# Moving a row load, a score product and a loop in the attention stage of a two-stage block kernel

## The chip, the cores and the metric

The kernel runs on one core of a Trainium2 chip. The metric is the device time of one execution in microseconds (us), median of several runs. The engines named here are TensorE (PE in the rows; PEld is its weight load), VectorE (DVE), ScalarE (ACT), GpSimd (POOL) and SyncE (SP), which here only issues DMAs (SPq in the rows).

## The reference

The reference is one transformer block on x (2 batches of 2048 rows, 512 wide) with a gated cross attention and a gated feed-forward part. Cut to what matters:

```python
x = x + tanh(g_xattn) * xattn(layernorm(x), ctx, mask, ...)   # 16 heads of 32, 128 keys per batch
x = x + tanh(g_ffn)   * ffn(layernorm(x), ...)                # 512 -> 2048 -> 512, dequantised weights

def xattn(x, kv, padding_mask, ...):
    q = layer_norm(x) @ w_q                  # per head
    k, v = layer_norm(kv) @ w_kv
    attn = softmax(where(mask == 0, -1e9, q @ k.T * SCALE))
    return (attn @ v) @ w_proj + b_proj
def ffn(x, ...):
    return x + 0.5 * (silu(layer_norm(x) @ w1 + b1) @ w2 + b2)
```

All is computed in float32 quality: most products are made of a high and a low part of each factor, so that one product is three matmuls (`split_product`).

## The kernel before, in words

The attention stage comes first and takes the span from 0 to about 455 us, the feed-forward stage the rest. The change touches the attention stage alone.

Attention works on 8 chunks of 512 rows. A chunk has 4 units (one for each group of 4 heads), so there are 32 units (`UNITS`), and a software pipeline runs steps k = -8 to 37 on every engine: unit numbers in this text are absolute, "step k" is the step in which the scores of unit k are made. In step k the engines do, in their order:

- **TensorE** (`step` at L573): maxima products of unit k+1 (L504), queries of unit k+2 in two halves (L218 to L220 into `ps_qm`), transposes of rows of x (L552), weighted values of unit k-1 (L537, L541), the transpose of the maxima of unit k+1 (L512), and then the four score products of unit k (L522, here s0 to s3), each into one of two banks, `ps_s[j % 2]`. So s2 waits until ScalarE has read s0's bank twice (`p_f` L686 and `p_hi` L688), and s3 until it has read s1's. From unit 5 to 31 the output projection of an earlier row tile stands among them in two halves of six matmuls: s0, s1, first half, s2, second half, s3.
- **ScalarE**: q_hi of unit k+2 (L675), x transposed (L695, L698), the row of maxima of unit k+1 (L705, `max_row`), and the eight exponentials of unit k.
- **VectorE**: take the maxima of unit k+1 (L788), the residual sum (L833), q_lo of unit k+2 (L795). Then, in each step whose number is a multiple of 4, `row_stats` (L841): it waits until the 512 rows of chunk k/4+2 are in `x_in`. In the step after it `normalise_rows` (L857) reads them for the last time. Behind `row_stats` in the same step stand the inverse of the softmax sums, two `p_lo` and the normalised output.
- **GpSimd**: the row scales of that chunk (L1008 to L1020), low parts.
- **SyncE** (`step` at L391): a load of x where one is due, the residual rows of tile k-4 (L408), the store of tile k-6 (L420), four small DMAs that put the maxima of unit k+1 into `q_pack` (L431, `pack_maxima`), and twelve DMAs that put the parts of the queries of unit k+2 there (L444, `pack_queries`). `pack_queries` of unit k+2 waits for its q_hi and q_lo and for the four scores of unit k, which read the same buffer. The scores of unit k wait for both packings of unit k.

`x_in` is one buffer of 512 rows (1 MB). `load_x(i, c)` (L379) waits until chunk n-1 is normalised (`norm_ready`) and then loads chunk n = 2i+c. Before the change it is called for chunk 0 at the start, and then in the steps with k % 4 == 2, for chunk k//4+3, which is two steps before `row_stats` of that chunk. The last load (chunk 8) brings the first rows of the attention's result for the feed-forward stage.

All engines but SyncE run their steps through `every_step` (L350): steps -8 to 7 are written out, then a loop on the engine runs 8 steps twice (i = 1, 2; units 8 to 23), then the rest is written out. SyncE has all of its steps written out. The order of DMAs is that of SyncE's program.

Of the kernel before, what the change touches and what calls it, by code (L numbers as in the profile page):

```python
# [223 lines left out]
def attention(nc, env):  # L224
# [16 lines left out]
    B, D, KB, FB, TT, KEYS, NCHUNK, SCALE = (g(n) for n in ("B", "D", "KB", "FB", "TT", "KEYS", "NCHUNK", "SCALE"))  # L241
# [6 lines left out]
    UNITS = NCHUNK * KB  # L248
# [3 lines left out]
    FIRST, LAST = -2 * KB, UNITS + 6  # L252
    PACK = 3 * HEAD + 1

    with ExitStack() as scope:  # L255
# [82 lines left out]
        def real(i, k, n):  # L338

            return not isinstance(i, int) or 0 <= PER * i + k < n  # L340
# [36 lines left out]
        @block.sync  # L377
        def _(sp):
            def load_x(i, c):  # L379

                if real(i, KB * c, UNITS + KB):
                    n = 2 * i + c
                    source = x_chunks[c % 2, i + c // 2, :, :, :] if real(i, KB * c, UNITS) else x1_chunks[0, 0, :, :, :]
                    if not real(i, KB * c, UNITS):
                        for stored in x1_stored:
                            sp.wait_ge(stored, 16 * TT // 2)
                    sp.lower_val(source.offset * 4)
                    after(sp, norm_ready, TT * n)
                    sp.dma_start(x_in[:, :, :], source).then_inc(x_loaded, 16)

            def step(i, k):  # L391
                if isinstance(i, int) and PER * i + k == UNITS - 2:
                    sp.wait_ge(q_done, UNITS)
                    g("load_w1")(sp, 0)
                if k == FIRST:
                    load_x(i, 0)
                if k % KB == 2:
                    load_x(i, k // KB + 3)
                tile = k - 4
                if isinstance(i, int) and PER * i + tile == 0:  # L400
                    sp.wait_ge(wq_lo_ready, 2)
                    sp.wait_ge(wp_lo_ready, 1)
                if real(i, tile, UNITS):
                    c, t = tile // KB, tile % KB
                    source = x_tiles[c % 2, i + c // 2, t, :, :]
                    sp.lower_val(source.offset * 4)
                    after(sp, x1_ready, PER * i + tile - 1)
                    sp.dma_start(x_res[t % 2][:, :], source).then_inc(res_loaded[t % 2], 16)  # L408
                if isinstance(i, int) and PER * i + k == UNITS:
                    sp.wait_ge(s_done, HG * UNITS)  # L410
                    sp.wait_ge(p_lo_dve, HG // 2 * UNITS)
                    sp.wait_ge(p_lo_pool, HG // 2 * UNITS)
                    g("load_w2")(sp, 0)
                tile = k - 6
                if real(i, tile, UNITS):
                    c, t = tile // KB, tile % KB
                    target = x1_tiles[c % 2, i + c // 2, t, :, :]
                    sp.lower_val(target.offset * 4)
                    after(sp, x1_ready, PER * i + tile + 1)
                    sp.dma_start(target, x1_out[t % 2][:, :]).then_inc(x1_stored[t % 2], 16)  # L420
                if real(i, k + 1, UNITS):
                    pack_maxima(i, k + 1)
                if real(i, k + 2, UNITS):
                    pack_queries(i, k + 2)

            def pack_maxima(i, k):
                v = PER * i + k
                sp.lower_val(v + 1)
                after(sp, max_row_ready, v + 1)
                for j in range(HG):  # L430
                    sp.dma_start(q_pack[k % 2][3 * HEAD:PACK, j, :].bitcast(F32),  # L431
                                 max_row[k % 2][j:j + 1, :].bitcast(F32)).then_inc(max_packed[k % 2], 16)

            def pack_queries(i, k):

                v = PER * i + k
                sp.lower_val(v + 1)
                sp.lower_val(HG * (v - 1))
                after(sp, q_hi_ready, v + 1)
                after(sp, q_lo_ready, v + 1)  # L440
                after(sp, s_done, HG * (v - 1))
                for n, part in enumerate((q_hi, q_lo, q_hi)):
                    for j in range(HG):
                        sp.dma_start(q_pack[k % 2][head_rows(n), j, :].bitcast(F32), part[k % 2][head_rows(j), :].bitcast(F32)  # L444
                                     ).then_inc(q_packed[k % 2], 16)

            def pack_keys():

                sp.wait_ge(k_top_ready, 1)
                for j in range(HG):  # L450
                    at = head_rows(j)
                    sp.dma_start(k_hi[at, :, :, j, :].bitcast(F32), k_top[at, :, :].bitcast(F32).rearrange("p m (b k) -> p m b k", b=B)
                                 ).then_inc(k_hi_loaded, 16)
                    for n in range(2):
                        sp.dma_start(k_pack[head_rows(n), j, :, :].bitcast(F32), k_top[at, :, :].bitcast(F32)
                                     ).then_inc(k_pack_loaded, 16)
                sp.wait_ge(k_rest_ready, 1)
                for j in range(HG):
                    sp.dma_start(k_pack[head_rows(2), j, :, :].bitcast(F32), k_rest[head_rows(j), :, :].bitcast(F32)
                                 ).then_inc(k_pack_loaded, 16)  # L460

            def load_context():
                sp.dma_start(ctx_sb[:, :, :], ctx.rearrange("b p d -> p b d")).then_inc(ctx_loaded, 16)
                load_vectors(sp, range(0, 5))

            def load_weights():
                w_kv = g("w_kv").rearrange("(k p) n -> p k n", p=P)
                sp.dma_start(wkv[:, :, 0:D], w_kv[:, :, 0:D]).then_inc(wk_loaded, 16)
                sp.dma_start(wq_raw[:, :, :], g("w_q").rearrange("(k p) n -> p k n", p=P)).then_inc(wq_loaded, 16)
                sp.dma_start(wkv[:, :, D:2 * D], w_kv[:, :, D:2 * D]).then_inc(wv_loaded, 16)  # L470
                sp.dma_start(wp_raw[:, :, :], g("w_proj").rearrange("(k p) n -> p k n", p=P)).then_inc(wp_loaded, 16)
                sp.dma_start(bp_rows[:, :], g("b_proj").partition_broadcast(P)).then_inc(bias_loaded, 16)
                sp.dma_start(b2_rows[:, :], g("fc2_bias").partition_broadcast(P)).then_inc(bias_loaded, 16)

            setup = {-8: load_context, -7: load_weights, -3: pack_keys}
            for k in range(FIRST, LAST):
                if k in setup:
                    setup[k]()
                step(0, k)

        @block.tensor
        def _(pe):
# [90 lines left out]
            def step(i, k):  # L573


                first, second = range(KB // 2), range(KB // 2, KB)
                if real(i, k + 1, UNITS):
                    scores_for_max(i, k + 1, (0, 1))
                if real(i, k + 2, UNITS):
                    queries(i, k + 2, first)  # L580
                if real(i, k + 1, UNITS):
                    scores_for_max(i, k + 1, (2, 3))
                if real(i, k + 2, UNITS):
                    queries(i, k + 2, second)
                if real(i, k + AHEAD, UNITS + KB):
                    turn_x(i, k + AHEAD)
                if real(i, k - 1, UNITS):
                    weighted_values(i, k - 1)
                if real(i, k + 1, UNITS):
                    turn_maxima(i, k + 1)  # L590
                if real(i, k, UNITS):
                    scores(i, k, 0)
                    scores(i, k, 1)
                if real(i, k - 5, UNITS) and not real(i, k - 5 + KB, UNITS):
                    if k % 2:
                        for blocks in (first, second):
                            project(i, k - 5, blocks)
                            project(i, k - 4, blocks)
                    return
                if real(i, k - 5, UNITS):  # L600
                    project(i, k - 5, first)
                if real(i, k, UNITS):
                    scores(i, k, 2)
                if real(i, k - 5, UNITS):
                    project(i, k - 5, second)
                if real(i, k, UNITS):
                    scores(i, k, 3)

            def turn_context():

# [787 lines left out]
```

## Time and profile before

| what | value |
|---|---|
| median of 3 runs | 1187.6 us (1187.03 to 1188.36) |
| the profiled execution: its own time | 1187.03 us |
| its span (first to last instruction) | 1185.2 us |
| mean granted TensorE clock | 0.978 of full speed |
| TensorE matmul busy | 93% of the span |
| VectorE, ScalarE, GpSimd busy | 54%, 33%, 29% |
| TensorE busy from 143 to 234 us | 85.05 of 91 us |

The page gives busy time over the whole span, and TensorE looks full everywhere. But a busy TensorE includes time at a lowered clock, and SyncE, whose instructions only issue DMAs, isn't in the list at all. The timeline is the view that shows it. In the rows further down a line of the timeline reads: start in us, duration in us, engine, source line, operation, output<-input with partitions and elements, how many instructions were merged in it, and in brackets the idle time ahead of it with what ended that.

### The profile page before, as it was taken

To read this page: it belongs to the slowest core of one execution; us is meant where nothing else is said; L and a number is where in the kernel's file an instruction comes from. 1 tells how busy PE (TensorE), PEld (TensorE's weight loads), DVE (VectorE), ACT (ScalarE), POOL (GpSimd) and SP (SyncE) were. 2 spreads that over 40 slices of the span, in tenths; PEclk is the share of its full clock that TensorE was granted. 3 is DMA by queue.
4 is the path that set the end of the run, shared out by engine and by line. 5 is a ranking of instruction groups with operands and counts; after the bars stand their busy time and mean duration, and the time that the engine had idled before them with its cause. 6 is when DMAs were issued, how large, how long until landed. Compare 5 with 4: busy or idle time off the path is not lost.

```text
span 1185.2 us, 15791 instructions
## 1 busy us (share of the span) xinstructions
PE 1099.8 (93%) x5433; PEld 846.1 (71%) x5433; DVE 638.3 (54%) x1039; ACT 390.2 (33%) x614; POOL 341.6 (29%) x344
## 2 busy tenths in 40 slices
PE   4687999999999748999999999999999999999998
PEld 3455666666666536888888888888888888888887
DVE  6777787777887637775235235335335335334312
ACT  3457667566766622331121111111111111111110
POOL 4445566565675433102102102102012012012000
PEclk9889999999999989999999999999999999999999
DMA  7534445545444467900000100100200200200000
GB/s 253 134 77 114 133 117 145 146 117 148 123 141 120 110 195 253 286 1 37 35 1 36 36 1 20 53 1 0 71 0 0 71 0 1 71 1 1 36 1 36
DMA packets 56571, 92.45 MB, mean 78 GB/s; under 512 B 12952, under 2 KB 14144, under 8 KB 56000
## 3 DMA queue, kind: packets, MB, share of 16 engines
q1 hardware_dynamic: 55752, 91.54, 26.0%
q8 instruction: 34, 0.56, 0.2%
q10 hardware_dynamic: 760, 0.14, 0.1%
q14 instruction: 25, 0.20, 0.1%
HBM read 47.34 MB, written 16.78 MB: 54 GB/s over the span
## 4 chain that ended last, share of the span: by engine, by line
PE 60%; DVE 1%; issue 0%; ACT 0%; DVEq 0%
PE ps_y L220 10%; PE ps_y L219 10%; PE ps_y L218 10%; PE ps_z L1216 10%; PE ps_z L1218 10%; PE ps_z L1217 10%; PE ps_h L1230 1%; DVE x L1299 0%; DVE w_lo L176 0%; DVE w_f L170 0%; ACT w_hi L161 0%; DVE y_hi L1276 0%; ACT y_f L1251 0%; DVEq L47 0%; DVE y_lo L1278 0%
## 5 line engine op out<-in xcount | busy, mean ns | idle before, releaser
L1276 DVE CAST y_hi<-y_f 128x512 fp32r<-128x512 f32 x128 | 62.5, 489 | 390.7 <-ACT y_f L1251 390.7
L1251 ACT ACTIVATE y_f<-ps_y,cols 128x512 f32<-128x512 f32 x128 | 88.1, 689 | 551.7 <-PE ps_y L220 551.7
L218 PE MATMUL ps_y<-xt_hi,w_hi 128*128 128x512 f32 x512 | 202.8, 396 | 2.2 <-PEq L255 2.2
L1216 PE MATMUL ps_z<-w_hi,y_hi 128*128 128x512 f32 x512 | 202.6, 396 | 1.4 <-DVE w_lo L176 1.4
L220 PE MATMUL ps_y<-xt_hi,w_lo 128*128 128x512 f32 x512 | 203.9, 398 | 0.0
L219 PE MATMUL ps_y<-xt_lo,w_hi 128*128 128x512 f32 x512 | 203.5, 397 | 0.0
L1218 PE MATMUL ps_z<-w_hi,y_lo 128*128 128x512 f32 x512 | 200.1, 391 | 0.0
L1217 PE MATMUL ps_z<-w_lo,y_hi 128*128 128x512 f32 x512 | 199.8, 390 | 0.0
L218 PEld LDWEIGHTS ps_y<-xt_hi,w_hi 128*128 128x128 f32 x512 | 96.6, 189 | 25.5 <-issue 2.6
L219 PEld LDWEIGHTS ps_y<-xt_lo,w_hi 128*128 128x128 f32 x512 | 97.0, 190 | 22.8
L220 PEld LDWEIGHTS ps_y<-xt_hi,w_lo 128*128 128x128 f32 x512 | 96.6, 189 | 22.6
L1216 PEld LDWEIGHTS ps_z<-w_hi,y_hi 128*128 128x128 f32 x512 | 96.2, 188 | 22.1 <-DVE w_lo L176 1.9
L1217 PEld LDWEIGHTS ps_z<-w_lo,y_hi 128*128 128x128 f32 x512 | 96.3, 188 | 20.7
L1218 PEld LDWEIGHTS ps_z<-w_hi,y_lo 128*128 128x128 f32 x512 | 96.1, 188 | 21.0
L998 POOL TENSOR_TENSOR p_lo<-p_f,p_hi 128x512 f16<-128x512 f32 x64 | 78.7, 1240 | 71.1 <-ACT p_hi L688 70.8
L1278 DVE TENSOR_TENSOR y_lo<-y_f,y_hi 128x512 fp32r<-128x512 f32 x128 | 96.4, 753 | 4.4
L686 ACT ACTIVATE p_f<-ps_s,fill_col 128x512 f32<-128x512 f32 x128 | 86.5, 676 | 24.6 <-PE ps_s L522 24.5
L788 DVE TENSOR_REDUCE maxima<-ps_max 128x4 f32<-128x512 f32 x128 | 81.9, 680 | 10.1 <-PE ps_max L504 9.9
L688 ACT ACTIVATE p_hi<-ps_s,fill_col 128x512 f16<-128x512 f32 x128 | 85.6, 669 | 0.0
L522 PE MATMUL ps_s<-q_pack,k_pack 97*128 97x512 f32 x128 | 52.8, 453 | 30.2 <-issue 19.0
L1354 POOL TENSOR_TENSOR ln_a<-x_mean_var,eps 128x4 f32<-128x4 f32 x7 | 1.5, 216 | 271.4 <-DVE x_mean_var L1321 271.4
L989 POOL TENSOR_TENSOR xt_lo<-xt_f,xt_hi 128x512 fp32r<-128x512 f32 x36 | 46.7, 1298 | 82.9 <-ACT xt_f L698 79.9
(161 smaller groups left out, 1592.6 us busy)
## 6 DMA issues: line engine op xcount, KB each, us to landing
q_pack<-q_hi SPq DMA_DIRECT2D x256, 64.0 KB, 2.0
x_in<-in_x SPq DMA_DIRECT2D x8, 1024.0 KB, 6.3
q_pack<-q_lo SPq DMA_DIRECT2D x128, 64.0 KB, 2.0
x_res<-in_x SPq DMA_DIRECT2D x32, 256.0 KB, 3.2
x_dram<-x_out SPq DMA_DIRECT2D x32, 256.0 KB, 3.3
q_raw<-in_L_ffn_fc_q SPq DMA_DIRECT2D x8, 1024.0 KB, 15.2
s_raw<-in_L_ffn_fc_scales SPq DMA_DIRECT2D x8, 1024.0 KB, 16.9
x_in<-x_dram SPq DMA_DIRECT2D x4, 1024.0 KB, 5.5
```

Of the source, the lines that this page charges most:

```text
L218: nc.tensor.matmul(out, s_hi, m_hi, start=(k == 0), stop=False)
L219: nc.tensor.matmul(out, s_hi, m_lo, start=False, stop=False)
L220: last = nc.tensor.matmul(out, s_lo, m_hi, start=False, stop=(k == n - 1))
L686: nc.scalar.activation(p_f[j][:, :], ps_s[j % 2][:, :], ACT.Exp, bias=fill_col[:, b:b + 1]).then_inc(p_f_ready, 1)
L688: nc.scalar.activation(p_hi[j][:, :], ps_s[j % 2][:, :], ACT.Exp, bias=fill_col[:, b:b + 1]).then_inc(p_hi_ready, 1)
L788: nc.vector.reduce_max(maxima[k % 2][:, t, :], ps_max[t % 2][:, :].rearrange("p (j n) -> p j n", j=HG), AX.X).then_inc(max_taken, 1)
L998: nc.gpsimd.tensor_tensor(p_lo[j][:, :], p_f[j][:, :], p_hi[j][:, :], ALU.subtract).then_inc(p_lo_pool, 1)
L1216: nc.tensor.matmul(ps_z[t][:, :], hi, w2_hi[:, f, :], start=(f == 0), stop=False)
L1217: nc.tensor.matmul(ps_z[t][:, :], hi, w2_lo[:, f, :], start=False, stop=False)
L1218: last = nc.tensor.matmul(ps_z[t][:, :], lo, w2_hi[:, f, :], start=False, stop=(f == FB - 1))
L1251: nc.scalar.activation(y_f[f % 2][:, :], ps_y[f % 2][:, :], ACT.Silu, bias=b1_c[:, f:f + 1]).then_inc(y_f_ready, 1)
L1278: nc.vector.tensor_tensor(y_lo[f % 4][:, :], y_f[f % 2][:, :], y_hi[f % 4][:, :].bitcast(F32), ALU.subtract).then_inc(y_lo_ready, 1)
```

## The change

Three edits, all in the attention stage. SyncE calls `load_x` in the steps with k % 4 == 0, for chunk k//4+2, instead of in those with k % 4 == 2 for chunk k//4+3. SyncE runs its steps through `every_step` as the other engines do, so units 8 to 23 are a loop of 8 steps run twice. TensorE issues the last score product, s3, right behind s2, ahead of the second half of the projection.

```diff
@@ SyncE, step @@
-                if k == FIRST:
-                    load_x(i, 0)
-                if k % KB == 2:
-                    load_x(i, k // KB + 3)
+                if k % KB == 0:
+                    load_x(i, k // KB + 2)
@@ SyncE @@
-            setup = {-8: load_context, -7: load_weights, -3: pack_keys}
-            for k in range(FIRST, LAST):
-                if k in setup:
-                    setup[k]()
-                step(0, k)
+            every_step(sp, step, {-8: load_context, -7: load_weights, -3: pack_keys})
@@ TensorE, step @@
                 if real(i, k, UNITS):
                     scores(i, k, 2)
+                    scores(i, k, 3)
                 if real(i, k - 5, UNITS):
                     project(i, k - 5, second)
-                if real(i, k, UNITS):
-                    scores(i, k, 3)
```

On SyncE, step 4 of the kernel before, from the queries of unit 5 on (`q_pack1` is the buffer of odd units; x_res0 is the first instruction of step 4):

```order
L444 DMA q_pack1<-q_hi1 32x512 [waits s_done,q_lo_ready,q_hi_ready]
L444 DMA q_pack1<-q_hi1 32x512 x3
L444 DMA q_pack1<-q_lo1 32x512 x4
L444 DMA q_pack1<-q_hi1 32x512 x4
L408 DMA x_res0<-in_x 128x512 [waits wp_lo_ready,wq_lo_ready]
```

The same place now:

```order
L442 DMA q_pack1<-q_hi1 32x512 [waits s_done,q_lo_ready,q_hi_ready]
L442 DMA q_pack1<-q_hi1 32x512 x3
L442 DMA q_pack1<-q_lo1 32x512 x4
L442 DMA q_pack1<-q_hi1 32x512 x4
L389 DMA x_in<-in_x 128x4x512 [waits norm_ready]
L406 DMA x_res0<-in_x 128x512 [waits wp_lo_ready,wq_lo_ready]
```

The 1 MB load of chunk 3 now stands behind the twelve DMAs of unit 5, at the head of step 4; it stood at the head of step 2. In the loop, where the next one stands, there are register instructions beside it (step 8, with the first of the maxima of unit 9):

```order
L389 DMA x_in<-in_x 128x4x512 [waits norm_ready]
L404 ISA
L406 DMA x_res0<-in_x 128x512 [waits x1_ready]
L416 ISA
L418 DMA x1_dram<-x1_out0 128x512 [waits x1_ready]
L426 REGISTER_ALU
L429 DMA q_pack1<-max_row1 1x16x32 [waits max_row_ready]
```

The instructions named ISA and REGISTER_ALU set addresses and wait values and aren't in the program before.

On TensorE, unit 5 before, from s2 to the maxima products of the next step (`ps_s0` and `ps_s1` are the two score banks):

```order
L522 MATMUL ps_s0<-q_pack1,k_pack 128x512
L218 MATMUL ps_xp<-wp_hi,o_hi0 128x512
L219 MATMUL ps_xp<-wp_lo,o_hi0 128x512
L220 MATMUL ps_xp<-wp_hi,o_lo0 128x512
L218 MATMUL ps_xp<-wp_hi,o_hi0 128x512
L219 MATMUL ps_xp<-wp_lo,o_hi0 128x512
L220 MATMUL ps_xp<-wp_hi,o_lo0 128x512
L522 MATMUL ps_s1<-q_pack1,k_pack 128x512
L504 MATMUL ps_max0<-k_hi,q_hi1 128x512
```

And now:

```order
L516 MATMUL ps_s0<-q_pack1,k_pack 128x512
L516 MATMUL ps_s1<-q_pack1,k_pack 128x512
L218 MATMUL ps_xp<-wp_hi,o_hi0 128x512
L219 MATMUL ps_xp<-wp_lo,o_hi0 128x512
L220 MATMUL ps_xp<-wp_hi,o_lo0 128x512
L218 MATMUL ps_xp<-wp_hi,o_hi0 128x512
L219 MATMUL ps_xp<-wp_lo,o_hi0 128x512
L220 MATMUL ps_xp<-wp_hi,o_lo0 128x512
L498 MATMUL ps_max0<-k_hi,q_hi1 128x512
```

s3 (into `ps_s1`) has no matmuls between it and s2 any more; the six of the projection stand behind it.

## Rows read from the trace of the kernel before

**Rows 1.** Timeline of SyncE, from the load in step 22 to step 24
```profile
322.34 0.52 SPq L389 DMA_DIRECT2D x_in<-x_dram  x1
...
334.43 0.58 SPq L408 DMA_DIRECT2D x_res<-in_x  x1
...
335.55 2.42 SPq L431 DMA_DIRECT2D q_pack<-max_row  x4
338.08 3.40 SPq L444 DMA_DIRECT2D q_pack<-q_hi  x4
...
344.05 2.49 SPq L444 DMA_DIRECT2D q_pack<-q_hi  x4
346.59 0.58 SPq L408 DMA_DIRECT2D x_res<-in_x  x1
```

**Rows 2.** Timeline of VectorE, row statistics in steps 0, 4, 8, 24, then maxima
```profile
64.02 2.46 DVE L841 BATCH_NORM_STATS2 x_stats<-x_in 128x6 f32<-128x512 f32 x4
...
108.38 2.46 DVE L841 BATCH_NORM_STATS2 x_stats<-x_in 128x6 f32<-128x512 f32 x4
...
154.05 2.47 DVE L841 BATCH_NORM_STATS2 x_stats<-x_in 128x6 f32<-128x512 f32 x4
...
340.33 2.46 DVE L841 BATCH_NORM_STATS2 x_stats<-x_in 128x6 f32<-128x512 f32 x4
...
346.64 1.27 DVE L788 TENSOR_REDUCE maxima<-ps_max 128x4 f32<-128x512 f32 x2
```

**Rows 3.** Timeline, start of the units: maxima row 0, SyncE, VectorE, TensorE
```profile
56.95 0.56 ACT L705 CAST max_row<-ps_max 4x512 fp32r<-4x512 f32 x1
57.60 2.48 SPq L431 DMA_DIRECT2D q_pack<-max_row  x4
...
67.73 0.59 SPq L431 DMA_DIRECT2D q_pack<-max_row  x1
...
68.83 1.29 DVE L788 TENSOR_REDUCE maxima<-ps_max 128x4 f32<-128x512 f32 x2 [0.58 <-PE ps_max L504]
...
71.51 1.05 PE L504 MATMUL ps_max<-k_hi,q_hi 128*128 128x512 f32 x2
```

**Rows 4.** Timeline of ScalarE, rows of maxima of units 4, 8, 10, 11, 12
```profile
98.58 0.57 ACT L705 CAST max_row<-ps_max 4x512 fp32r<-4x512 f32 x1 [0.65 <-PE ps_max L512]
...
144.92 0.58 ACT L705 CAST max_row<-ps_max 4x512 fp32r<-4x512 f32 x1 [0.65 <-PE ps_max L512]
...
166.28 0.58 ACT L705 CAST max_row<-ps_max 4x512 fp32r<-4x512 f32 x1 [0.73 <-PE ps_max L512]
178.88 0.58 ACT L705 CAST max_row<-ps_max 4x512 fp32r<-4x512 f32 x1 [0.57 <-PE ps_max L512]
189.22 0.57 ACT L705 CAST max_row<-ps_max 4x512 fp32r<-4x512 f32 x1 [0.73 <-PE ps_max L512]
```

**Rows 5.** One tile's answer for x_in: issue of the load to its landing
```profile
DMA to landing us min/median/max: 5.4/6.3/8.4
```

**Rows 6.** Timeline of TensorE: s2, s3 of units 2 and 24
```profile
90.33 0.49 PE L522 MATMUL ps_s<-q_pack,k_pack 97*128 97x512 f32 x1 [1.35 <-ACT p_hi L688]
91.47 0.50 PE L522 MATMUL ps_s<-q_pack,k_pack 97*128 97x512 f32 x1 [0.65 <-ACT p_hi L688]
...
333.20 0.50 PE L522 MATMUL ps_s<-q_pack,k_pack 97*128 97x512 f32 x1
...
334.92 0.40 PE L522 MATMUL ps_s<-q_pack,k_pack 97*128 97x512 f32 x1
335.15 0.63 PE L504 MATMUL ps_max<-k_hi,q_hi 128*128 128x512 f32 x2
```

**Rows 7.** Timeline of TensorE: a wait ahead of the scores of unit 16
```profile
239.75 0.47 PE L522 MATMUL ps_s<-q_pack,k_pack 97*128 97x512 f32 x1 [2.85 <-issue]
```

**Rows 8.** Windows (length; busy PE, PEld, DVE, ACT, POOL; granted clock; DMA)
```profile
242.00:244.00 2.00, 2.00 (x6) 1.52 (x6) 1.53 (x3) 1.93 (x4) 0.00 (x0) 0.50 0.64 137
```

**Rows 9.** Timeline of SyncE, first weight load of the feed-forward stage
```profile
415.79 0.58 SPq L182 DMA_DIRECT2D q_raw<-in_L_ffn_fc_q  x1
```

## The prediction

> **What bounds the kernel now.** I read the busy times first and then the timeline, engine by engine, over the attention stage; the feed-forward stage, which has two thirds of the span, isn't touched by any edit and is taken as it is. TensorE looks like the bound of attention (85.05 us busy in a window of 91, in the table). The timeline of SyncE, which the page's busy list leaves out, tells another thing: its instructions stand end to end. From the residual load of step 23 to that of step 24 it goes 12.2 us (334.43 to 346.59), in a sequence of 18 DMAs of which four take 2.42 us, so about 0.62 us each, and nothing in it is a wait of note [rows 1]. One group of four took 3.40 us there where its neighbour took 2.49, so a step without such a hitch costs 12.2 - 0.9 = 11.2 us, and one with the 1 MB load 0.6 more.
>
> TensorE needs less for a step where nothing stops it: from the row of maxima of unit 11 to that of unit 12 it goes 10.3 us (178.88 to 189.22) [rows 4]. So SyncE falls behind the other engines until they run out of packed queries, as at 239.75, where TensorE had waited 2.85 us for them [rows 7]. Over five chunks, from the statistics of step 4 to those of step 24, the two bounds together make 232.0 us, 46.4 a chunk (108.38 to 340.33) [rows 2]. How far SyncE is behind can be read for step 24: VectorE begins the statistics of that step at 340.33 [rows 2], while SyncE gets to its first instruction of it at 346.59 [rows 1]. That is harmless only because the load which those statistics read was issued two steps earlier, at 322.34 [rows 1]: 18 us before use, and a load lands 5.4 to 8.4 us after issue, at the median 6.3 [rows 5].
>
> **The load, the main term.** After the change the load of chunk k/4+2 is SyncE's first instruction of step k, and `row_stats` of the same step waits for it. I work out when SyncE can get there at best. Ahead of it stand the maxima of unit k (4 DMAs) and the queries of unit k+1 (12). At the start, where SyncE has no arrears, the row of maxima of unit 0 begins at 56.95, its packing at 57.60, and step 0 of SyncE at 67.73 [rows 3]: 10.8 us behind the row of maxima. The queries of unit k+1 also wait for the four scores of unit k-1; I allow 0.3 us for that, an estimate between nothing and the 0.6 by which s3 comes earlier in the new order (below): 11.1 us. The load lands 6.3 later, at 17.4 us behind the row of maxima of unit k.
>
> Before, the statistics of step 8 began 9.1 us behind the row of maxima of unit 8 (144.92 [rows 4], 154.05 [rows 2]). So VectorE comes to a load that is still 8 us away, even with SyncE on time. Behind that wait, on VectorE, stand the inverse of the sums, two p_lo, the output and then the maxima of unit k+2; statistics to maxima take 6.3 us (340.33 to 346.64) [rows 2], and TensorE, whose queue is in order, can't pass the second pair of its maxima products before that. It had no slack there: the same spacing, statistics to the next but one row of maxima, is 12.2 us (154.05 to 166.28) [rows 2, 4].
>
> A cycle of four steps, from statistics to statistics, then is: 12.2 to the row of maxima of unit k+2; 12.6 to that of unit k+3 (166.28 to 178.88), in which VectorE's normalising of rows decides; 10.3 + 0.9 to that of unit k+4 (the 0.9 is the score product, below); 17.4 to the landing. That is 53.4. To this I add 1.5 for the clock. TensorE stands idle for some 7 us in each cycle. After its 2.85 us wait at 239.75 [rows 7] the granted clock was 0.50, that is 1.2 GHz, in 242 to 244 us [rows 8]; some 3 us of work at that level instead of 2.4 GHz lose 1.5. Sum 54.9 a cycle against 46.4, 8.5 more.
>
> The first cycle: in step 0 the load is issued at 67.7 and lands at 74.0, 10.0 after the statistics now begin (64.02 [rows 2]). VectorE had 0.6 us of idle time before its next maxima at 68.83, and TensorE came to need the first two of them only at 71.51 [rows 3], 2 us after they were there: 7.5 us get through. The row of maxima of unit 4 moves from 98.58 [rows 4] to 106.1, step 4 of SyncE begins at 117.0 (with 10.8, since no projection stands there yet), the load lands at 123.3. Five cycles of 54.9 put the statistics of step 24 at 397.8, 57.5 later than now.
>
> The end of the stage: from those statistics to the first weight load, SyncE's mark in step 30, it is 75.5 us now (340.33 [rows 2] to 415.79 [rows 9]), at SyncE's pace. After the change SyncE has idled and starts level: 15.6 to the packing of the maxima of unit 26, 12.3 to that of 27, three steps of 11.2, 10.1 for the last maxima and queries, and about 1.5 for hitches: 73.1, so 2.4 are given back. From that load on everything hangs on SyncE as now. **Sum for the load and the score product: 57.5 - 2.4 = 55 us.**
>
> **The score product.** s3 waits for ScalarE's second pass over s1's bank. Units 1 to 4 have no projection and so already stand in the new order: there s3 comes 1.14 us behind s2 (90.33, 91.47) [rows 6]. In unit 24 it comes 1.72 behind it, with six matmuls between, and the next step begins 1.95 behind s2 (333.20, 334.92, 335.15) [rows 6]. In the new order s3 starts at 1.14, and the six matmuls, 0.23 apart, come after it: the next step begins some 2.8 behind s2, so 0.9 later (bounds: 0, if ScalarE were faster in the new order, and 1.14). In 27 units that would be 24 us if TensorE bounded them all. But it decides only where neither VectorE nor SyncE does, by the cycle above in one of four steps: 0.9 x 5 = 4.5 us, within the 55. What it gives, an earlier end of the four scores by 0.6, is in the 0.3 us above; in the last steps SyncE at 11.2 and TensorE at 11.2 are level.
>
> **The loop.** Each step in it gets about three register instructions on SyncE. The attention stage shows none on SyncE, so I bound them by the nearest rows: TensorE, ScalarE and VectorE work in the loop with such waits, and a unit there takes the same 10.3 us that it takes at best [rows 4], so nothing is one end; as much as one DMA issue, 0.62 us a step [rows 1], is the other. I take 0.1 a step, nearer to the row of the same kind. It counts only between a row of maxima and the load, so under 1 us in all, up to 3 by the upper bound. The hitches of 0.9 us [rows 1] may come less often or more; one on each path to a load would be 0.9 x 6 = 5, and none would take 1.5 off. `norm_ready`, on which the load waits, is given three steps' work before it is asked for in the new place, so that wait goes; nothing then hangs on it.
>
> The sum is 1185.2 + 55 = 1240 of span; the execution lay 1.8 above its span (1187.03 to 1185.2), and the median of the runs 0.6 above that execution: **1243 us**.
>
> One price that a page states: the Trainium skill (DMA: Bandwidth & Descriptors, on the anatomy of one DMA, for those issued by GpSimd) has about 2.0 us plus the bytes by 436 KB a microsecond, which is an estimate of 4.4 us for this load; by it each landing would be 1.9 earlier and the result about 13 us lower, 1230. The nine loads of this kernel, issued by SyncE, took 5.4 or more.
>
> **The rivals.**
>
> *The load stays hidden (0.08).* If SyncE came to step k at least 6.3 us ahead of VectorE's statistics, the main term would vanish. The cycle would be the present 46.4 with TensorE's 0.9 in two of its steps less what SyncE's hitches overlap: 0 to 1.5 a cycle, 1188 to 1195 us. For it speaks that the load still stands ahead of its reader in program order; against it that SyncE is 6.3 us behind at step 24 (346.59 to 340.33) [rows 1, 2] and at best 2 behind at step 4 and later, since 11.1 is more than 9.1. The Trainium skill (Trainium Kernel Development and Optimization, best practices) would have DMA and compute overlap by double buffering, and here the issue ahead of the reader would seem to do for that.
>
> *Faster (0.06).* The 1 MB load now goes ahead of the maxima packing in steps 2, 6, 10 and so on, and in unit 16 TensorE waited 2.85 us for packed data [rows 7] with the clock loss of 1.5 behind it. At a step where TensorE is held by VectorE anyway that collision is free. If the late landing cost VectorE less than 1 us, and the loop took SyncE's hitches away (0.9 a chunk, six chunks [rows 1]), 4.4 + 5 = 9 us would be won: 1178. It decides from the same point, SyncE 5.3 us or more ahead.
>
> *The clock falls in most units (0.14).* The idle of 0.9 us ahead of s3, each unit, may be enough to lower the granted clock. It would cost 1.5 in one or two steps of each cycle and in five of the last seven units, 15 to 22 us on top: about 1262. For it: one 2.85 us wait did that [rows 7, 8]. Against it: the new gap is a third of that, and six matmuls stand on either side of s2 and s3.
>
> *The changed places do nothing (0.02):* s3 bound by something else and the load early; 1187.6.
>
> **How the numbers follow.** The forecast has 0.70. Its own range: landing at 5.4 instead of 6.3 in seven loads takes 6 off, no clock loss 8, the score product at nothing 5: about 1224 with all of them. Landing at 8.4 adds 15 and a hitch on each path 5: 1263. To hold 8 in 10 it takes in the clock rival: 1220 to 1266. A measurement of this kernel tells about 0.2% from no change. Faster has the 0.06, same 0.02 and a part of the first rival, 0.04 in all, slower 0.90.
>
> **What would show it.** In the profile after: VectorE's L841 waits for the DMA of x_in seven times, some 8 us each (10 the first time); TensorE's maxima products wait for VectorE as long; statistics stand 54 to 55 us apart and the SyncE timeline has idle time ahead of the maxima packings; in units 5 to 31 s3 stands 1.14 behind s2. The feed-forward stage keeps its length. It would be wrong if the statistics didn't wait, or if the cycle were under 50: then SyncE had more lead than the rows say. If s3 stood further back than 1.14, or the granted clock fell in units far from a load, the third rival would be at work.

## The result and the profile after

The changed kernel takes 1244.7 us (median of 3 runs, 1244.65 to 1246.11) against 1187.6: 4.8% slower, ratio 1.0484 with a 95% interval of 1.046 to 1.0508. A second measurement, beside other kernels in a later job, gave 1248.7 against 1189.7, ratio 1.0494 (1.0473 to 1.0514). 1243 was forecast, in a range of 1220 to 1266.

The profiled execution has a span of 1244.7 us, 59.5 more than before. All of it stands in the attention stage: the feed-forward stage's first product begins at 515.4 instead of 456.2 and the rest of the span has 729.3 us against 729.0.

The sums of waits by pair in the profile after (engine, line, what it waited for; us in total, times, the longest):

```profile
DVE x_stats L834 <- DMA x_in<-in_x: 50.7, 6, 9.0
DVE x_stats L834 <- DMA x_in<-x_dram: 8.5, 1, 8.5
PE ps_max L498 <- DVE maxima L781: 55.3, 11, 8.2
PE ps_s L516 <- ACT p_hi L681: 27.5, 36, 2.3
```

Before, VectorE never waited for this load. Now it does so seven times, 59.2 us in all, and the second pair of maxima products on TensorE waits for VectorE nearly as long. 59.2 us of wait and 59.5 us of span lie close together, but that isn't yet the proof: the kernel before lost time of its own to SyncE's pace, and part of the waits stands in its place. The experiments separate them.

One cycle of the timeline after, all engines, from the load of step 12 to the statistics of step 16. It answers to [rows 2] and [rows 4]; L834 is the statistics, L698 the row of maxima, L781 the maxima, L498 their products:

```profile
228.34 0.58 ACT L698 CAST max_row<-ps_max 4x512 fp32r<-4x512 f32 x1 [0.57 <-PE ps_max L506]
229.05 0.41 SPq L389 DMA_DIRECT2D x_in<-in_x  x1
234.99 1.29 DVE L834 BATCH_NORM_STATS2 x_stats<-x_in 128x6 f32<-128x512 f32 x2 [7.74 <-DMA x_in<-in_x]
241.22 1.27 DVE L781 TENSOR_REDUCE maxima<-ps_max 128x4 f32<-128x512 f32 x2
241.94 1.39 PE L498 MATMUL ps_max<-k_hi,q_hi 128*128 128x512 f32 x2 [6.95 <-DVE maxima L781]
249.06 0.58 ACT L698 CAST max_row<-ps_max 4x512 fp32r<-4x512 f32 x1 [0.82 <-PE ps_max L506]
260.23 0.58 ACT L698 CAST max_row<-ps_max 4x512 fp32r<-4x512 f32 x1 [0.57 <-PE ps_max L506]
271.49 0.58 ACT L698 CAST max_row<-ps_max 4x512 fp32r<-4x512 f32 x1 [0.73 <-PE ps_max L506]
284.36 0.40 SPq L389 DMA_DIRECT2D x_in<-in_x  x1
290.56 1.88 DVE L834 BATCH_NORM_STATS2 x_stats<-x_in 128x6 f32<-128x512 f32 x3 [8.98 <-DMA x_in<-in_x]
```

The reader sees the load leave at 229.05 and VectorE, which had been idle for 7.74 us, begin at 234.99. Its maxima come 6.2 later, the same 6.3 as in [rows 2], and TensorE goes on 0.7 behind them after 6.95 idle. The statistics stand 55.6 apart here, on average 55.2 over five cycles (125.41 to 401.37), where they stood 46.4 apart.

SyncE has idle time now. Its timeline behind that load:

```profile
229.65 0.38 SPq L406 DMA_DIRECT2D x_res<-in_x  x1
...
236.93 2.49 SPq L442 DMA_DIRECT2D q_pack<-q_lo  x4
239.46 0.74 SPq L442 DMA_DIRECT2D q_pack<-q_hi  x1
...
243.57 0.36 SPq L418 DMA_DIRECT2D x_dram<-x_out  x1
249.66 2.43 SPq L429 DMA_DIRECT2D q_pack<-max_row  x4
```

From 243.9 to 249.66 it waits for the row of maxima, which hangs on VectorE's late maxima. In [rows 1] it stood end to end. So the queue that makes the load late is itself held up by the load, once in each cycle, and can't use that time to get ahead.

The granted clock behind the wait (windows; columns as in [rows 8]):

```profile
242.00:244.00 2.00, 2.00 (x5) 1.40 (x6) 2.00 (x4) 0.00 (x0) 1.92 (x4) 0.50 0.27 66
244.00:246.00 2.00, 2.00 (x7) 1.51 (x6) 0.28 (x1) 0.07 (x1) 1.89 (x2) 0.50 0.93 237
```

TensorE works at the lower level, 0.50 or 1.2 GHz, in these 4 us after its 6.95 us idle. The window of 240 to 242 us, in which it was still idle, has 0.50 already, and that of 246 to 248 us 0.80.

### The profile page after: what moved, and what is told of

Its sections match the earlier page's. It is cut to its first block, busy times and chain, and to the rows that moved or that the text cites. A ratio compares the mean times of both kernels' runs of the same rounds, so it can differ in the third digit from the quotient of the medians.

```text
span 1244.7 us, 15876 instructions
## 1 busy us (share of the span) xinstructions
PE 1112.7 (89%) x5433; PEld 851.2 (68%) x5433; DVE 631.7 (51%) x1039; ACT 388.1 (31%) x614; POOL 338.4 (27%) x344
## 4 chain that ended last, share of the span: by engine, by line
PE 58%; DVE 0%; issue 0%; ACT 0%; DVEq 0%
PE ps_y L220 10%; PE ps_y L219 10%; PE ps_y L218 9%; PE ps_z L1209 9%; PE ps_z L1211 9%; PE ps_z L1210 9%; PE ps_h L1223 1%; DVE x L1292 0%; DVE w_lo L176 0%; DVE w_f L170 0%; ACT w_hi L161 0%; DVE y_hi L1269 0%; ACT y_f L1244 0%; DVEq L47 0%; DVE y_lo L1271 0%
## 5 line engine op out<-in xcount | busy, mean ns | idle before, releaser
L498 PE MATMUL ps_max<-k_hi,q_hi 128*128 128x512 f32 x128 | 49.5, 463 | 56.8 <-DVE maxima L781 55.3
L991 POOL TENSOR_TENSOR p_lo<-p_f,p_hi 128x512 f16<-128x512 f32 x64 | 75.3, 1192 | 63.8 <-ACT p_hi L681 63.8
L781 DVE TENSOR_REDUCE maxima<-ps_max 128x4 f32<-128x512 f32 x128 | 82.1, 682 | 20.0 <-PE ps_max L498 20.0
L516 PE MATMUL ps_s<-q_pack,k_pack 97*128 97x512 f32 x128 | 55.8, 479 | 37.3 <-ACT p_hi L681 27.5
```

Of the source, the lines that this page charges most:

```text
L781: nc.vector.reduce_max(maxima[k % 2][:, t, :], ps_max[t % 2][:, :].rearrange("p (j n) -> p j n", j=HG), AX.X).then_inc(max_taken, 1)
L991: nc.gpsimd.tensor_tensor(p_lo[j][:, :], p_f[j][:, :], p_hi[j][:, :], ALU.subtract).then_inc(p_lo_pool, 1)
```

## The experiments

Ratios are to the kernel before, measured in the same job; its median was 1187.6 to 1189.9 us in the four jobs, so medians of different jobs can differ by 2 us without a reason in the kernel. "Row to load" is the time from the row of maxima of unit k to the load of step k on SyncE, "cycle" the mean spacing of the statistics over steps 4 to 24. after_again and load_loop_again are second timings of the changed kernel and of load_loop, side by side.

| kernel | median us | ratio (95% interval) | cycle us | waits of the statistics |
|---|---|---|---|---|
| before | 1187.6 | 1 | 46.4 | none |
| after | 1244.7 | 1.0484 (1.046 to 1.0508) | 55.2 | 59.2 in 7 |
| load_only | 1250.1 | 1.0518 (1.0486 to 1.055) | 55.9 | 74.2 in 7 |
| s3_only | 1187.9 | 0.9991 (0.9976 to 1.0006) | 47.2 | none |
| load_s3 | 1246.9 | 1.0482 (1.0445 to 1.0519) | 55.6 | 59.9 in 7 |
| load_loop | 1249.8 | 1.0516 (1.048 to 1.0552) | 55.9 | 75.0 in 7 |
| after_again | 1248.7 | 1.0494 (1.0473 to 1.0514) | 55.4 | 60.9 in 7 |
| load_loop_again | 1250.6 | 1.0522 (1.0496 to 1.0547) | 56.0 | 72.9 in 7 |
| act_load | 1189.6 | 1.0000 (0.9983 to 1.0017) | 46.9 | 3.5 in 5 |
| load_step3 | 1189.5 | 1.0002 (0.9984 to 1.002) | 46.6 | 5.0 in 4 |
| load_ahead_q | 1190.1 | 1.0009 (0.9996 to 1.0022) | 47.2 | 8.9 in 6 |
| after_one_max | 1242.0 | 1.0431 (1.0391 to 1.047) | 55.0 | 56.7 in 7 |
| one_max | 1171.5 | 0.9839 (0.9811 to 0.9868) | 44.5 | none |
| one_max_w1 | 1165.1 | 0.9794 (0.9773 to 0.9814) | 44.5 | none |

### Each edit by itself

The load alone:

```diff
 # kernel before
-                if k == FIRST:
-                    load_x(i, 0)
-                if k % KB == 2:
-                    load_x(i, k // KB + 3)
+                if k % KB == 0:
+                    load_x(i, k // KB + 2)
```

> The kernel before with the load moved to the steps with k % 4 == 0, and nothing else. Theory 1 (the late landing is the cost): VectorE's row statistics wait for the load seven times, 7 to 8 us each, spacing of the statistics 54 to 55 us; the score product is not there, which takes 0.9 us off one step in each cycle, but the scores then end 0.6 later ahead of the packing on SyncE. Time 1239 to 1244 us, at least 50 of the 57 us. Theory 2 (the score product in 27 units, or the loop's register instructions, carry it): under 1215 us here.

It took 1250.1 us, 6 above the upper end of that. Its ratio of 1.0518 is not below the 1.0484 of the whole change, so the load carries all of the loss; theory 2 is out. If anything it lies above the changed kernel (the intervals overlap), which no theory expected.

The score product alone:

```diff
 # kernel before
                     scores(i, k, 2)
+                    scores(i, k, 3)
                 if real(i, k - 5, UNITS):
                     project(i, k - 5, second)
-                if real(i, k, UNITS):
-                    scores(i, k, 3)
```

> The kernel before with s3 right behind s2, and nothing else. Theory 1: in 27 units s3 stands 1.14 us behind s2 and the next step begins 0.9 later, but SyncE's pace of 11.2 to 12.2 us a step hides most of it: 1188 to 1194 us. Theory 2 (TensorE bounds each unit): 0.9 x 27 = 24 us, 1212 us. Theory 3 (the small idle time lowers the granted clock in most units): over 1215 us.

1187.9 against 1189.9 in the same job: no difference that can be measured. Theory 1 had 1188 to 1194; theories 2 and 3 are out. The wait itself is as forecast. TensorE's timeline in unit 24 of this kernel, which answers to [rows 6]:

```profile
335.81 0.50 PE L522 MATMUL ps_s<-q_pack,k_pack 97*128 97x512 f32 x1
336.95 0.50 PE L522 MATMUL ps_s<-q_pack,k_pack 97*128 97x512 f32 x1 [0.64 <-ACT p_hi L687]
338.67 0.61 PE L504 MATMUL ps_max<-k_hi,q_hi 128*128 128x512 f32 x2
```

s3 stands 1.14 behind s2 and the next step begins 2.86 behind s2, where it was 1.95: 0.9 us in each such unit, as worked out. A unit then takes 11.2 us on TensorE, and 27 units would make 24 us. What sets that off are other waits of TensorE that become shorter, and SyncE's pace. Their sums in the window of 110 to 420 us, this kernel:

```profile
PE ps_s L522 <- ACT p_hi L687: 18.1, 27, 1.3
PE ps_max L504 <- DVE maxima L787: 5.8, 7, 1.0
PE ps_s L522 <- issue: 4.0, 2, 2.7
```

and before:

```profile
PE ps_max L504 <- DVE maxima L788: 11.5, 8, 1.9
PE ps_s L522 <- issue: 8.2, 4, 2.9
PE ps_s L522 <- ACT p_hi L688: 2.0, 2, 1.3
```

16 us more of waits for ScalarE, 10 us less of the two others; the granted clock of that window was 0.99 instead of 0.98. SyncE waited 3.4 us in all in that window before and 0.8 us here: its issues fill it in both kernels, and they set the end.

The two pairs that leave one edit out of the change. First the loop left out:

```diff
 # kernel after
-            every_step(sp, step, {-8: load_context, -7: load_weights, -3: pack_keys})
+            setup = {-8: load_context, -7: load_weights, -3: pack_keys}
+            for k in range(FIRST, LAST):
+                if k in setup:
+                    setup[k]()
+                step(0, k)
```

> The changed kernel with SyncE's steps written out again instead of looped: load and score product stay. Theory 1: the loop costs under 1 us, up to 3: 1241 to 1245 us. Theory 2: the loop's register and address instructions delay SyncE ahead of each load: 5 us or more below the changed kernel's 1244.7, so under 1240 us. In the changed kernel SyncE reached the load 11.6 to 13.1 us behind the row of maxima, where 11.1 was forecast; if the loop is the reason, that falls to 11.1 here.

1246.9, 2 us above theory 1 and far from theory 2. The ratio is 1.0482 (1.0445 to 1.0519) against 1.0484 and 1.0494 of the changed kernel: the loop does nothing that can be measured. Row to load stayed at 11.0 to 12.8 us from step 4 on, so the loop isn't why it is longer than the 11.1 of the forecast.

Then the score product left out (the same edit as s3_only, backwards):

> The changed kernel with the score product s3 back behind the second half of the projection. Theory 1: 0.9 us less in one step of each of five cycles and nothing in the step whose maxima lead to the load: 1239 to 1243 us. Theory 2 (the score product counts in every unit): 1244.7 - 24 = 1221 us.

1249.8, not 1239 to 1243 and not 1221: both theories missed. With the load late, the new place of the score product doesn't cost 4.5 us, as the prediction had it; if anything it gives some. The two kernels side by side:

> The changed kernel once more, beside the next one on the same chip. 1243 to 1248 us.

> The changed kernel with s3 back behind the second half of the projection, timed against the changed kernel in the same job. Theory A (what the first four runs suggest: the moved score product saves time once the load is late): 3 to 5 us slower than the changed kernel. Theory B (as predicted, it costs 4.5 us there): 4 to 5 us faster. Theory C: within 1.5 us of it.

1248.7 for the changed kernel and 1250.6 without the score product: ratios 1.0494 (1.0473 to 1.0514) and 1.0522 (1.0496 to 1.0547). Theory B is out. Between A and C the runs don't decide. Within a job, the kernel without the new place was 1.9 us slower here, and 3.2 us slower in the pair load_only and load_s3, which differ in this edit alone; the intervals of the ratios overlap in both.

Why it costs nothing can be read. Without the new place of the score product most units of a cycle are 10.3 us apart, with it 11.2. But SyncE has 11.2 us of issue for each. The rows of maxima of units 10, 11 and 12 and the load of step 12 in load_loop:

```profile
194.76 0.58 ACT L699 CAST max_row<-ps_max 4x512 fp32r<-4x512 f32 x1 [1.06 <-PE ps_max L506]
205.02 0.58 ACT L699 CAST max_row<-ps_max 4x512 fp32r<-4x512 f32 x1 [0.57 <-PE ps_max L506]
215.37 0.58 ACT L699 CAST max_row<-ps_max 4x512 fp32r<-4x512 f32 x1 [0.73 <-PE ps_max L506]
...
231.10 0.41 SPq L389 DMA_DIRECT2D x_in<-in_x  x1
```

The load stands 15.7 us behind its row of maxima here, and 12.7 to 15.7 from step 4 on; in the changed kernel it is 11.3 to 13.1. What TensorE gains ahead of the load, SyncE's arrears take back: from the row of maxima of unit k+2 to the load of step k+4 it is 34.3 to 36.9 us in load_loop (mean of five cycles 35.9) and 34.3 to 36.3 (mean 35.3) in the changed kernel. The sums of SyncE's waits in load_loop (110 to 420 us) show where it had time to spare. The first two stand behind each late load; elsewhere it waited 5.3 us in all:

```profile
SPq L429 <- ACT max_row L699: 36.1, 7, 7.8
SPq L406 <- DVE x_out L827: 10.3, 5, 2.3
SPq L47 <- PE ps_s L516: 5.3, 7, 0.9
```

### Why the load is late

Is it the place in SyncE's queue, or the step? ScalarE issues the load in this kernel, at the head of the same step; the score product and the loop stay as changed:

```diff
 # kernel after; load_x is defined on both engines, steps below 0 stay on SyncE
@@ SyncE @@
-                if k % KB == 0:
+                if k < 0 and k % KB == 0:
                     load_x(i, k // KB + 2)
@@ ScalarE @@
             def step(i, k):
+                if k >= 0 and k % KB == 0:
+                    load_x(i, k // KB + 2)
                 if real(i, k + 2, UNITS):
                     take_queries(i, k + 2)
```

> The changed kernel, but from step 0 on the load of x is issued by ScalarE at the head of the same step, not by SyncE behind its packing DMAs. Theory 1 (what makes the load late is its place in SyncE's queue): ScalarE begins its step some 3 us ahead of VectorE's statistics, so they wait some 3 us instead of 8; the cycle falls from 55.2 to 48 to 50 us, time 1203 to 1215 us. Theory 2 (the transfer itself is slow at this place, or any load in the same step as its reader costs the same): 1235 us or more.

1189.6, ratio 1.0000: the whole loss is gone. The two other edits are both in this kernel, so together they cost nothing where the load is in time. The mechanism of theory 1 holds, its size was wrong: ScalarE came to the load 5.8 to 7.1 us ahead of the statistics and not 3.

```profile
337.84 0.39 ACTq L674 DMA_DIRECT2D x_in<-x_dram  x1
344.10 2.47 DVE L848 BATCH_NORM_STATS2 x_stats<-x_in 128x6 f32<-128x512 f32 x4 [0.89 <-DMA x_in<-x_dram]
```

The statistics wait 0.89 us here (step 24), 8.50 in the changed kernel. The Trainium skill (Trainium Kernel Development and Optimization, Key Constraints) says that DMAs issued from different engines share the same DMA engines, and that issuing from several saves only the sequencer's issue time. On the first point the trace agrees: the transfer itself took no less from ScalarE (median 6.2 us from issue to landing, 5.9 in the changed kernel). What was saved is more than the load's own issue of 0.4 us. The load no longer stands in one queue behind the packings and behind what these wait for: from its row of maxima to the load it was 0.7 us in step 0 and 4.3 to 4.9 from step 4 on, not 11.3 to 13.1.

Then the distance by itself, in the kernel before:

```diff
 # kernel before
-                if k % KB == 2:
+                if k % KB == 3:
                     load_x(i, k // KB + 3)
```

> The kernel before with the load one step later (k % 4 == 3, chunk k//4+3), one step ahead of its reader. Theory 1 (a threshold: nothing is lost while SyncE gets to the load some 6 us ahead of the statistics): in the trace of before SyncE begins those steps 5.6 to 8.7 us ahead, so waits of 0 to 1 us, 1188 to 1194 us. Theory 2 (lead and time are proportional, two steps cost 57): 1205 to 1220 us.

1189.5, ratio 1.0002. The loads left 5.5 to 7.9 us ahead of the statistics, which waited 5.0 us in four times, 3.6 at the longest. One of the two steps costs nothing, the other all 57 us: theory 2, by which lead and time are proportional, is out.

And the twelve DMAs that lie between:

```diff
 # load_s3
-                if k % KB == 0:
+                if k < 0 and k % KB == 0:
                     load_x(i, k // KB + 2)
                 ...
                 if real(i, k + 1, UNITS):
                     pack_maxima(i, k + 1)
+                if k >= -1 and k % KB == 3:
+                    load_x(i, k // KB + 3)
                 if real(i, k + 2, UNITS):
                     pack_queries(i, k + 2)
```

> The changed kernel with SyncE's steps written out, and the load moved up by the twelve DMAs of the queries alone: behind the maxima of unit k, ahead of the queries of unit k+1. Theory 1 (the load is late because it stands behind that packing, which itself waits for the scores of unit k-1): it goes out some 3 us behind the row of maxima instead of 12, lands at the statistics or up to 1 us late: 1188 to 1195 us. Theory 2 (any place in the last step ahead of the reader is too late for SyncE): over 1210 us.

1190.1, ratio 1.0009. Row to load fell from 12 us to 3.0 to 4.6. The statistics waited 8.9 us in six times, 2.2 at the longest where up to 1 was expected, and even that shows in no time:

```profile
DVE x_stats L840 <- DMA x_in<-in_x: 8.0, 5, 2.2
DVE x_stats L840 <- DMA x_in<-x_dram: 0.9, 1, 0.9
```

So the load was late because of the packing of one unit's queries ahead of it, and of nothing farther ahead.

### SyncE's issue as the bound

The four DMAs of a row of maxima made one, in the kernel before and in the changed one:

```diff
-                for j in range(HG):
-                    sp.dma_start(q_pack[k % 2][3 * HEAD:PACK, j, :].bitcast(F32),
-                                 max_row[k % 2][j:j + 1, :].bitcast(F32)).then_inc(max_packed[k % 2], 16)
+                sp.dma_start(q_pack[k % 2][3 * HEAD:PACK, :, :].bitcast(F32),
+                             max_row[k % 2][:, :].bitcast(F32)).then_inc(max_packed[k % 2], 16)
 # and waits on max_packed count 16 for a unit instead of 64
```

> The kernel before with the four DMAs of a row of maxima made one. It takes 1.8 us of issue off each step of SyncE. Theory 1 (SyncE's issue is the bound of the attention stage before): a step goes from 11.7 to the 10.3 of TensorE where VectorE doesn't bound it, and the last maxima go out some 8 us earlier: 1165 to 1178 us. Theory 2 (TensorE is the bound, as its busy time has it): within 3 us of before.

1171.5, ratio 0.9839. So SyncE's issue bounds the stage before, as theory 1 has it. The cycle falls from 46.4 to 44.5 us, though, by 1.9 us only, while 1.9 us less of issue in each of four steps would be 7.5: the other engines' own 44.5 stands close behind. SyncE now begins to wait for scores, 38.9 us in 27 times in the window of 48 to 420 us, where it was 1.9 before:

```profile
SPq L47 <- PE ps_s L521: 38.9, 27, 2.7
```

> The changed kernel with the four DMAs of a row of maxima made one. Theory 1 (the load waits behind SyncE's issue): each load is issued 1.9 us earlier behind its row of maxima, and SyncE needs two packings less by 1.9 in each cycle: statistics wait some 6 us instead of 8, cycle 52 to 53.5 us, time 1222 to 1234 us. Theory 2 (only the transfer matters): 1240 to 1246 us.

1242.0, ratio 1.0431 (1.0391 to 1.047) against 1.0484 and 1.0494: some 6 us better than the changed kernel, with intervals that just touch one another, where 11 to 22 were forecast. The time lies in the range of theory 2, but act_load and load_ahead_q have shown that the transfer isn't the cost. The statistics still wait 56.7 us. The reason is in SyncE's waits of that kernel (48 to 420 us):

```profile
SPq L428 <- ACT max_row L697: 50.6, 9, 10.7
SPq L47 <- PE ps_s L515: 39.2, 25, 2.4
```

The time saved ahead of the queries is waited out at their head, for the scores of unit k-1 (25 times, 1.6 us on average; 3.7 us in all in the changed kernel). The load stood 11.2 to 12.3 us behind its row of maxima from step 4 on, hardly less than in the changed kernel. So the chain that decides when the load leaves is: scores of unit k-1, twelve DMAs of queries, load. The maxima packing lies beside the scores. Only at step 0, where no scores are waited for, was row to load shorter by nearly the full amount, 9.0 instead of 10.6.

### A kernel faster than both

In one_max TensorE still waited 5.06 us ahead of the last scores, because their maxima go out behind 2 MB of weights (the load of [rows 9]):

```diff
 # one_max
-                if isinstance(i, int) and PER * i + k == UNITS - 2:     # ahead of everything in the step
-                    sp.wait_ge(q_done, UNITS)
-                    g("load_w1")(sp, 0)
                 ...
                 if real(i, k + 1, UNITS):
                     pack_maxima(i, k + 1)
+                if isinstance(i, int) and PER * i + k == UNITS - 2:
+                    sp.wait_ge(q_done, UNITS)
+                    g("load_w1")(sp, 0)
```

> The kernel with one DMA for a row of maxima, and the first weight load of the feed-forward stage (2 MB in two DMAs) issued behind the last row of maxima instead of ahead of it. With one_max TensorE waited 5.1 us ahead of the last scores, since the maxima landed behind those 2 MB. Theory 1: these 5 us go, 1164 to 1168 us. Theory 2 (the weights are on the path of what follows): 1170 to 1173 us as one_max.

1165.1, ratio 0.9794 (0.9773 to 0.9814): 2.1% faster than the kernel before (the interval reaches from 1.9 to 2.3%) and 6.7% faster than the changed one in the same job. The last scores in one_max:

```profile
410.39 1.19 PE L521 MATMUL ps_s<-q_pack,k_pack 97*128 97x512 f32 x2 [5.06 <-issue]
```

and here:

```profile
406.54 0.77 PE L521 MATMUL ps_s<-q_pack,k_pack 97*128 97x512 f32 x2
```

They begin 3.9 us earlier, without the wait. In one_max the pair behind the wait also ran at the lower clock (0.50 in 410 to 412 us; 1.19 us, against 0.77 here at 0.83).

## Why the prediction was right or wrong, by its own steps

**SyncE bounds the stage.** Confirmed by one_max, with the bound of the other engines only 1.9 us a cycle below it.

**The load lands behind its reader, about 8 us, seven times.** Confirmed: 7.5 to 9.0 us. The first time it was 9.0 and not 10, as that load landed after 5.5 us. Of the terms of a cycle, in the order of the prediction, with the cycle of steps 12 to 16 beside them:

| term | forecast | measured |
|---|---|---|
| statistics to the row of maxima of unit k+2, clock in it | 12.2 + 1.5 | 14.1 |
| to that of unit k+3 | 12.6 | 11.2 |
| to that of unit k+4 | 11.2 | 11.3 |
| from there to the load | 11.1 | 12.9 |
| landing | 6.3 | 6.2 |
| sum | 54.9 | 55.6 |

Two terms were off in opposite directions, and that the sum came out near is luck in this part. The normalising step was taken at 12.6, and in four of six cycles the unit took 11.2. The lines of VectorE in the changed kernel, first behind the statistics of step 12 (unit 11.2), then behind those of step 16 (unit 12.6):

```profile
247.17 2.88 DVE L850 TENSOR_SCALAR x_norm<-x_in,x_mean_var,ln_r 128x512 f32<-128x512 f32 x4
251.63 1.25 DVE L818 TENSOR_TENSOR p_lo<-p_f,p_hi 128x512 f16<-128x512 f32 x2
...
302.83 3.84 DVE L850 TENSOR_SCALAR x_norm<-x_in,x_mean_var,ln_r 128x512 f32<-128x512 f32 x4
308.25 2.23 DVE L818 TENSOR_TENSOR p_lo<-p_f,p_hi 128x512 f16<-128x512 f32 x2
```

The same six instructions took 4.1 us in one cycle and 6.1 in the other. It is so in each late-load kernel: where they are short the unit takes 10.0 to 11.3 us, where they are long 12.5 to 12.7. The new place of the score product isn't the reason, as load_loop has both kinds too (four short ones in six cycles), and s3_only, with the new place, has 12.6 or 12.7 in the cycles of steps 4 to 20. Why VectorE takes the one or the other time was not tested and stays open. And SyncE reaches the load 11.3 to 13.1 us behind the row from step 4 on, not 11.1. "SyncE on time" was too good: it is level at the first row of maxima behind the stall, and at 11.2 us of issue plus hitches a step it has lost 1.4 us by the packing of unit 16, the last ahead of that load (1.98 us behind its row, at 273.47, where the first of the cycle stood 0.60 behind).

**The first cycle.** 7.5 was to get through; from the row of maxima of unit 0 to the statistics of step 4 it is 66.8 now against 51.4, 15.4 more, where the same two terms of the forecast give 14.9. Apart from that the stage began 1.7 us later in the profiled execution (first row of maxima at 58.62, not 56.95). Between 56.7 and 58.6 it stands in kernels with and without each edit, so that belongs to the execution.

**The end of the stage.** 73.1 forecast, 73.1 measured (401.37 to the first weight load at 474.49). Here the terms hold too: 15.1 us to the packing of the maxima of unit 26 (15.6 forecast), 12.9 to that of 27 (12.3), 35.1 for three steps with hitches (35.1), 10.1 for the rest (10.1).

**The score product: this step failed.** It was to cost 0.9 in one step of each cycle, 4.5 us of the 55. The size in a unit was right, the place of it in the sum was not. Taking it out again made the late-load kernel no faster (load_loop_again was 1.9 us slower than the changed kernel beside it), and alone it does nothing (s3_only). The 11.2 us that I had as "10.3 + 0.9" from TensorE is SyncE's step as well; without the score product the units go back to 10.3 and the same time turns up between row and load. So what stands between the row of maxima of unit k+2 and the load of step k+4 is SyncE's issue, 35.3 us with the edit and 35.9 without it on average, and not TensorE's 0.9 us. The sum came out near only because the two are the same number.

**The loop.** Under 1 us was forecast, nothing measurable was found (load_s3). It took none of SyncE's hitches away either; what they are stays open. They weren't tested by themselves. The upper bound of 3 us was not needed.

**The clock.** The size of the 1.5 us behind each stall is borne out: between statistics and the row of maxima of unit k+2 it was 13.4 to 14.2 us (steps 4 to 20) against 12.1 to 12.3 before, 1.7 more on average. That this is the clock is argued and not separated, as no run has the stall without the fall. The windows above fit it: 4 us at half the level are 2 us of work. The new place of the score product doesn't add to it, since load_loop has 13.4 to 14.5. The prediction put the idle time ahead of s3 at 0.9 us, where its own rows of unit 2 have 0.65. That the clock would fall in most units did not happen: in s3_only, where 27 units have the new gap, the granted clock of 110 to 420 us was 0.99.

**The rivals.** The load did not stay hidden; with one step less of delay (load_step3) or ahead of the queries (load_ahead_q) it would have. The faster kernel did not come, as its condition, SyncE 5.3 us or more ahead, wasn't there: the statistics had been due 1.2 to 3.5 us before the load was even issued. The clock didn't fall in most units, and the changed places did not do nothing. The Trainium skill's price for the transfer (DMA: Bandwidth & Descriptors, Anatomy of one DMA; 4.4 us as an estimate, for DMAs issued by GpSimd) is not what these loads take: 5.5 to 9.1 us in the changed kernel, median 5.9. By that price the forecast would have been 1230.

## What to carry to other kernels

An engine that issues DMAs can be the bound of a stage without standing in any list of busy times: read its timeline end to end, and add up its issues for a step. What easing it gives ends where the next engine's bound begins; here that was 1.9 us a cycle of the 7.5 saved. The lead of a prefetch is counted in what its queue has to issue and to wait for ahead of it, not in steps of the program; here one step later was free and two cost 57 us, because the second put one unit's packing, and through it the scores of the unit before, ahead of the load. Before a load is moved, subtract the time at which its queue gets there from the time at which its reader does.

## What the runs showed of the hardware

One small DMA on this queue took 0.62 us to issue, whether it moved 2 KB or 64 KB, and one DMA for four rows took 0.64 (one_max). The 1 MB load took 0.38 to 0.58. So merging four DMAs took 1.9 us of issue off a step, and the kernel became 18 us faster.

A 1 MB load from HBM landed 5.5 to 6.3 us after SyncE issued it from step 0 on in the changed kernel, and 5.8 to 7.1 us after ScalarE did. In the changed kernel the granted clock was 0.50 around a TensorE wait of 6.95 us and in the 4 us behind it; the gap of 0.64 us in every unit left it up (0.99 in s3_only). In the kernel before, two nearly equal waits for the maxima differ: behind the one of 1.72 us, which ended at 173.76, the windows to 178 us have 1.00, and behind the one of 1.71 us, which ended at 219.87, that of 221 to 223 us has 0.50. So the length of one wait alone did not settle it. The four normalising instructions of VectorE took 2.9 us in some cycles and 3.8 in others, same shapes and same program.
